# Routed experts on gathered blocks of 128 token-expert pairs instead of on all tokens

## Chip, cores and metric

The kernel runs on the 8 cores of one Trainium2 chip, one sequence of 512 tokens on each; the weights are the same for all. The metric is the device time of the slowest core in microseconds (us). The kernel before has a median of 433.49 us over 3 runs (432.38 to 433.56).

## What is computed

A block with two gated parts, per core on x of 512 tokens x 512 channels:

```python
x = x + tanh(g_xattn) * cross_attention(layernorm(x), ctx)          # 16 heads of 32
y = layernorm(x)
h = y + causal_latent_attention(rmsnorm(y, w_ln1))                  # 16 heads
xn = rmsnorm(h, w_ln2)
# mixture of experts, E = 8, two per token, I = 256, one shared expert
g = silu(xn @ Wg[e]); u = xn @ Wu[e]; expert_e = (g * u) @ Wd[e]
probs = softmax(xn @ Wgate + expert_bias); topk_p, topk_i = top_k(probs, 2)
comb = sum(one_hot(topk_i) * topk_p / sum(topk_p))                  # [token, expert]
x = x + tanh(g_ffn) * (h + shared(xn) + sum_e comb[:, e] * expert_e(xn))
```

Everything is float32. The kernel makes each product out of three TensorE products of "main" and "rest" parts (`TERMS`): a value is rounded to float32r (main, a copy on ScalarE), and what the rounding left out (rest) is the value less its main, a subtraction on VectorE or GpSimd.

## The kernel before

It is written engine by engine, each with its instructions in the order of its own program; only semaphores bind them. Both attentions come first and fill the first 278 us. This case is about what follows, the mixture of experts, `STEPS = 9` steps: step 0 is the shared expert, step n the routed expert n - 1, each over all 512 tokens.

- **SyncE** (L257 to L272) loads the raw weights of a step, gate and up beside each other (`GU = 2048` floats a partition, L265) and down (1024, L268), into two places in turn (`gu_raw`, `d_raw`), and stores the four tiles of the result at the end (L271).
- **GpSimd** multiplies gate and up by `w_ln2` (`scale_gate_up`, L358, four pieces a step) and makes the rest of the hidden values (L453).
- **ScalarE** makes the mains of the weights (`gu_main_of` L609, `d_main_of` L615), silu (L660) and the main of the hidden values (L664).
- **VectorE** makes the rests of the weights (`gu_rest_of` L886, `d_rest_of` L891), gate times up (L984), and adds each of the four token tiles to `x_tok`, times the share of the token for this expert (`add`, L973). Between step 0 and step 1 it works out the two experts of each token and their shares, from L944 to L965 (`comb`).
- **TensorE** runs `wide(n, 0)` (gate), `wide(n, 1)` (up), each 24 products of 512 columns, and `down(n - 1)`, 24 more, all recorded at L51, the line of the helper `split_sum`. In step 0 it also runs the router's `logits` (L1340) and turns them (L1370). `keep_clock` (L1032) puts products nobody reads into short waits ahead of the experts.

All eight banks of PSUM, the memory that TensorE writes, are in use: four for gate and up, four for the tiles of `down`.

## Time and profile before

| | |
|---|---|
| median of 3 runs | 433.49 us |
| the profiled execution, its own time | 433.46 us |
| its span on the slowest core, core 7, from first to last instruction | 431.7 us |
| what lies around the span | 1.8 us |
| spans of the eight cores | 429.0 to 431.7 us |
| TensorE busy | 404.4 us, 94% of the span |
| VectorE / ScalarE / GpSimd busy | 236.3 / 157.9 / 174.8 us |
| moved by DMA | 26.7 MB |

A span covers one core. The time of an engine is the sum of its instructions, without its waits. A matmul's row has the stretch in which it was in flight, so that the mean of one can be longer than the distance to the next; the distance is the stretch of a run of them divided by their count.

### The profile page before, as it was taken

What the parts mean: (1) busy time and instruction counts of PE and PEld (TensorE: products, weight loads), DVE (VectorE), ACT (ScalarE), POOL (GpSimd) and SP (SyncE); (2) the same over time, 40 slices, a digit from 0 to 9 for tenths busy, and PEclk for the clock granted to TensorE, in tenths of its full rate; (3) what the DMA queues carried; (4) which work ended last, traced back from release to release, by engine and by line L of the source; (5) the groups of instructions that cost most, each with busy time, mean ns of one, the idle gap of its engine ahead of it and who ended that gap; (6) DMA issues with size and microseconds to landing.
All of it is one profiled execution on the core that took longest, in us unless ns stands there. A gap on an engine that the chain in (4) does not pass through costs nothing.

```text
span 431.7 us, 7139 instructions; the slowest of 8 cores (429.0 to 431.7 us)
## 1 busy us (share of the span) xinstructions
PE 404.4 (94%) x3030; PEld 280.8 (65%) x3030; DVE 236.3 (55%) x395; ACT 157.9 (37%) x207; POOL 174.8 (40%) x168
## 2 busy tenths in 40 slices
PE   2789999999997899999999998999999999999996
PEld 2567664434435677775555556778888888888885
DVE  0484746778428654734455566685725635634524
ACT  1446144556671232123445342544331332332110
POOL 1248730033662251353345333755726626621201
PEclk9999999999999999999999999999999999999999
DMA  7960120003000000015000002304343033010002
GB/s 144 337 177 7 68 99 2 2 0 99 2 2 0 2 1 2 2 40 206 2 2 2 3 2 102 143 0 153 140 147 126 21 146 110 37 50 0 0 2 97
DMA packets 5599, 26.69 MB, mean 62 GB/s; under 512 B 896, under 2 KB 896, under 8 KB 3648
## 3 DMA queue, kind: packets, MB, share of 16 engines
q1 hardware_dynamic: 5328, 25.97, 18.1%
q0 software_dynamic: 240, 0.27, 0.4%
q8 instruction: 24, 0.39, 0.4%
q14 instruction: 7, 0.06, 0.0%
HBM read 25.19 MB, written 1.05 MB: 61 GB/s over the span
## 4 chain that ended last, share of the span: by engine, by line
PE 82%; DVE 6%; POOL 4%; issue 3%; ACT 2%; DMA 2%; SPq 0%; DVEq 0%; POOLq 0%; ACTq 0%
PE banks L51 46%; PE banks L1045 11%; PE banks L1053 7%; PE banks L1140 5%; PE banks L1127 5%; PE banks L1149 4%; DMA stage<-in_ctx 2%; PE banks L1057 1%; POOL arena L304 1%; ACT prob L535 1%; POOL prob L413 1%; DVE neg_max L728 1%; PE banks L1340 1%; DVE st L805 1%; DVE x_tok L802 1%
## 5 line engine op out<-in xcount | busy, mean ns | idle before, releaser
L51 PE MATMUL banks<-oT,arena 128*128 128x512 f32 (+1 forms) x456 | 100.1, 378 | 0.0
L51 PEld LDWEIGHTS banks<-oT,arena 128*128 128x128 f32 x456 | 82.4, 188 | 16.1
L728 DVE TENSOR_REDUCE neg_max<-banks 128x1 f32<-128x512 f32 (+3 forms) x128 | 69.1, 585 | 41.7 <-PE banks L1057 26.9
L535 ACT ACTIVATE prob<-banks 128x1024 f32<-128x1024 f32 (+3 forms) x64 | 54.2, 862 | 66.6 <-PE banks L1045 66.3
L1053 PE MATMUL banks<-qk 32*128 32x512 f32 (+2 forms) x384 | 60.3, 395 | 0.2
L453 POOL TENSOR_TENSOR xT<-prob,xT 128x1024 fp32r<-128x1024 f32 x9 | 21.7, 2406 | 79.7 <-ACT xT L664 79.7
L1045 PE MATMUL banks<-qk 32*128 32x512 f32 (+2 forms) x384 | 50.4, 392 | 3.5 <-DVE neg_max L728 1.7
L1045 PEld LDWEIGHTS banks<-qk 32*128 32x128 f32 x384 | 27.6, 183 | 37.2 <-issue 20.1
L51 PE MATMUL banks<-arena,xT 128*128 128x512 f32 x216 | 50.3, 389 | 0.0
L51 PEld LDWEIGHTS banks<-arena,xT 128*128 128x128 f32 x216 | 40.5, 188 | 8.4
L51 PE MATMUL banks<-xT,arena 128*128 128x512 f32 (+1 forms) x180 | 41.1, 382 | 1.8 <-ACT v L468 1.1
L984 DVE TENSOR_TENSOR prob<-banks,prob 128x1024 f32<-128x1024 f32 x9 | 11.0, 1224 | 49.2 <-PE banks L51 49.2
L1053 PEld LDWEIGHTS banks<-qk 32*128 32x128 f32 x384 | 33.5, 183 | 6.1 <-DVE neg_max L728 3.6
L51 PEld LDWEIGHTS banks<-xT,arena 128*128 128x128 f32 x180 | 31.4, 188 | 9.1 <-ACT v L468 1.9
L973 DVE SCALAR_TENSOR_TENSOR x_tok<-banks,sums,x_tok 128x512 f32<-128x512 f32 x32 | 24.0, 751 | 16.2 <-PE banks L51 15.2
L413 POOL TENSOR_SCALAR_AFFINE_SELECT prob<-prob 128x256 f32<-128x256 f32 x32 | 14.3, 452 | 43.8 <-ACT prob L535 43.6
L1140 PE MATMUL banks<-prob,ones 128*32 128x512 f32 (+3 forms) x256 | 28.8, 522 | 0.9 <-POOL prob L413 0.9
L1127 PE MATMUL banks<-prob,v 128*32 128x512 f32 (+3 forms) x256 | 28.9, 524 | 0.4 <-POOL prob L413 0.4
L664 ACT ACTIVATE xT<-prob 128x1024 fp32r<-128x1024 f32 x9 | 9.6, 1062 | 47.8 <-DVE prob L984 47.8
L358 POOL TENSOR_SCALAR stage<-stage,w 128x512 f32<-128x512 f32 x20 | 26.6, 1350 | 0.0
L1149 PE MATMUL banks<-arena,oT 128*128 128x512 f32 x96 | 23.6, 398 | 2.9 <-DVE oT L771 2.9
L751 DVE RECIPROCAL o_norm<-sums 128x128 f32<-128x128 f32 (+1 forms) x18 | 21.8, 1210 | 7.4 <-ACT sums L564 7.4
(165 smaller groups left out, 565.9 us busy)
## 6 DMA issues: line engine op xcount, KB each, us to landing
stage<-in_experts SPq DMA_DIRECT2D x5, 1024.0 KB, 6.0
v<-in_experts SPq DMA_DIRECT2D x4, 1024.0 KB, 6.0
sums<-in_experts SPq DMA_DIRECT2D x5, 512.0 KB, 3.9
stage<-in_Wq SPq DMA_DIRECT2D x2, 1024.0 KB, 5.3
prob<-in_experts SPq DMA_DIRECT2D x4, 512.0 KB, 4.1
stage<-in_ctx SPq DMA_DIRECT2D x2, 512.0 KB, 6.9
prob<-in_W_k SPq DMA_DIRECT2D x2, 512.0 KB, 11.3
x_tok<-in_x SPq DMA_DIRECT2D x1, 1024.0 KB, 13.4
```

The source lines that it names most:

```text
L51: last = pe.matmul(out, stationary(a, k), moving(b, k), start=(n == 0), stop=(n == 3 * len(chunks) - 1))
L358: last = nc.gpsimd.tensor_scalar(part, part, w2[:, k:k + 1], 1.0, ALU.mult, ALU.mult)
L453: nc.gpsimd.tensor_tensor(hT[:, n % 2, 1], hidden, hT[:, n % 2, 0].bitcast(F32), ALU.subtract).then_inc(hid_rest, 1)
L535: nc.scalar.activation(prob[:, k % 2, 2 * p:2 * p + 2, q0:], banks[:, 2 * p:2 * p + 2, at:at + T - q0], ACT.Exp, scale=(D2 if causal else ...
L728: nc.vector.tensor_reduce(neg_max_of[:, h:h + 1, t], bank[at][:, 0:(t + 1) * P if causal else T], AX_X, ALU.max, negate=True).then_inc(s.m ...
L751: last = nc.vector.reciprocal(o_norm[:, at], sum_out[:, at])
L973: nc.vector.scalar_tensor_tensor(out=x_tok[:, t], in0=banks[:, 4 + t, :], scalar=share, in1=x_tok[:, t], op0=ALU.mult, op1=ALU.add).then_i ...
L1045: return pe.matmul(to, *terms[n], start=(n == 0), stop=(n == len(terms) - 1))
L1053: return pe.matmul(to[:, 0:width], *terms[n], start=(n == 0), stop=(n == len(terms) - 1 and not causal), skip_group_check=causal)
L1127: last = pe.matmul(bank[PV_BANK][head(h), first:], v[:, k, c:c + HD], prob[:, place % 2, h, first:], start=(place == 0), stop=(place == TT ...
L1140: last = pe.matmul(bank[SUM_BANK][head(h), first:], ones[:], prob[:, place % 2, h, first:], start=(place == 0), stop=(place == TT - 1), sk ...
L1149: product = pe.matmul(bank[out_bank[t]], oT[:, a_, g, t * P:(t + 1) * P], w[:, b_, g, :], start=(g == 0 and n == 0), stop=(g == G - 1 and ...
```

## The change

The shared expert stays as it is, over all tokens, but in halves of 256 tokens. The routed experts are computed for the pairs (token, expert) that the router chose, 1024 on each core. The pairs of one expert are put into blocks of 128; `SLOTS = 15` blocks are enough for any choice (eight experts, 1024 pairs), and 15 are always computed, empty places standing for 128 rows of zeros behind the 512 tokens.

1. **Routing.** From the one-hot rows of the two chosen experts, TensorE counts how many pairs stand before each (`ranks`), VectorE makes of this the block and the place of each pair, TensorE turns that with `rows_and_shares` into the token and share of each place of each block (`row_at`, `share`), and VectorE works out whose weights the seven blocks beyond an expert's first use (`over_from`). ScalarE, VectorE and GpSimd each load the seven numbers into registers (`value_load`, in the order TENSOR_LOAD). Eleven constants for it are made on GpSimd in the causal attention (`route_constants`).
2. **Rows.** The normalised rows, times `w_ln2`, are stored to `rows_of_y` in memory by ScalarE's queue. For each block GpSimd issues an indirect DMA that gathers 128 rows of 2 KB (`gather`), TensorE turns them (`turn_rows`), and main and rest are made.
3. **A block.** `gate_up` is 12 products of 512 columns (rows stationary, gate and up beside each other moving), in two parts of 6; silu and product are over 256 elements; two transposes (`turn_hidden`), main and rest of 256 elements, and `s_down`, 6 products of 512. VectorE multiplies with the share (`take_rows`), and an indirect DMA that adds in memory (`scatter`) puts the 128 rows onto `out`. Each scatter waits for the one before it.
4. **Weights.** All eight experts' raw weights have a place of their own (`raws`, 1.5 MB each); five are loaded by the end of attention, three later. They are no longer multiplied by `w_ln2`. Main and rest are made once per block, into two places in turn: mains on ScalarE (2 x 1024 for gate and up, 1024 for down), gate and up's rest on VectorE, down's rest on GpSimd.
5. **Result.** ScalarE's queue stores the four tiles of `x_tok` after the shared expert; the scatters add to them.

The core of the diff (constants, places of buffers and names of semaphores left out):

```diff
-STEPS = E + 1
+SLOTS = 2 * E - 1
+ORDER = (4, 0, 1, 2, 3, 5, 6, 7)
...
@@ GpSimd
+        def rest_of_down(i, raw):
+            pool.wait_ge(s_d_main, SEEN + i + 1)
+            w = expert_w[(i + 1) % 2]
+            nc.gpsimd.tensor_tensor(w[:, 1, GU:WE], raw[:, GU:WE], w[:, 0, GU:WE].bitcast(F32),
+                                    ALU.subtract).then_inc(s_d_rest, 1)
+        def gather(i):
+            slot = (ORDER[i] if i < E else i)
+            if i >= 2:
+                pool.wait_ge(s_turned, SEEN + i - 1)
+            nc.gpsimd.indirect_dma_start(picked[i % 2], None, rows_of_y,
+                                         bass.IndirectOffsetOnAxis(row_at[:, slot:slot + 1], 0)
+                                         ).then_inc(picked_in[i % 2], 16)
+        def scatter(i):
+            slot = (ORDER[i] if i < E else i)
+            pool.wait_ge(s_taken, SEEN + i + 1)
+            if i:
+                pool.wait_ge(scattered, 16 * i)
+            nc.gpsimd.indirect_dma_start(out, bass.IndirectOffsetOnAxis(row_at[:, slot:slot + 1], 0),
+                                         row_out[i % 2], None, compute_op=ALU.add).then_inc(scattered, 16)
...
+        hidden_rest(0)
+        pool.wait_ge(y_stored, 16)
+        pool.wait_ge(zeros_out, 32)
+        pool.wait_ge(rows_ready, SEEN + 1)
+        gather(0)
+        hidden_rest(1)
+        gather(1)
+        pool.wait_ge(over_ready, SEEN + 1)
+        starts = [nc.gpsimd.value_load(over_from[0:1, n:n + 1], min_val=0, max_val=(E - 1) * WE) for n in range(E - 1)]
+        for i in range(SLOTS):
+            if i == 2:
+                pool.wait_ge(stored, TT * 16)
+            if i >= 2:
+                scatter(i - 2)
+            if i + 2 < SLOTS:
+                if i:
+                    gather(i + 2)
...
@@ ScalarE
+        s_gu_mains(1, raw_of(ORDER[1]))
+        s_main_of(0)
+        for t in range(TT):
+            act.wait_ge(added, t + 1)
+            act.dma_start(out[t * P:(t + 1) * P], x_tok[:, t]).then_inc(stored, 16)
+        act.wait_ge(over_ready, SEEN + 1)
+        starts = [nc.scalar.value_load(over_from[0:1, n:n + 1], min_val=0, max_val=(E - 1) * WE) for n in range(E - 1)]
+        for i in range(SLOTS + 1):
+            if i:
+                s_silu_of(i - 1)
+            if i and i + 1 < SLOTS:
+                s_gu_mains(i + 1, raw_for(i + 1))
+            if i:
+                sh_main_of(i - 1)
+            if i + 1 < SLOTS:
+                s_main_of(i + 1)
+            if 0 < i < SLOTS:
+                s_d_main_of(i, raw_for(i))
...
@@ VectorE
+        rest_of_rows(0)
+        rest_of_gu(1, raw_of(ORDER[1]))
...
+        starts = [nc.vector.value_load(over_from[0:1, n:n + 1], min_val=0, max_val=(E - 1) * WE) for n in range(E - 1)]
+        for i in range(SLOTS + 1):
+            if i:
+                s_hidden_of(i - 1)
+            if i and i + 1 < SLOTS:
+                rest_of_gu(i + 1, raw_for(i + 1))
+            if i >= 2:
+                take_rows(i - 2)
+            if i:
+                rest_of_hidden(i - 1)
+            if i + 1 < SLOTS:
+                rest_of_rows(i + 1)
+        take_rows(SLOTS - 1)
...
@@ TensorE
-        for n in range(STEPS):
...
+        ranks()
+        wide(1, 0, (1,))
+        wide(1, 1)
...
+        down(0)
+        down(1)
+        rows_and_shares()
+        pe.wait_ge(hid_rest, 2)
+        down(2)
+        down(3)
+        turn_rows(0)
+        for i in range(SLOTS + 1):
+            if i < SLOTS:
...
+                gate_up(i, 0)
+            if i:
+                turn_hidden(i - 1)
+            if i + 1 < SLOTS:
+                turn_rows(i + 1)
+            if i < SLOTS:
+                gate_up(i, 1)
+            if i:
+                s_down(i - 1)
```

How the instructions stand, at three places. TensorE before, from the second half of the shared expert's gate to the routed experts: a `MATMUL` on `oT` is a product of gate or up, one on `xT` a product of down, L1370 turns the logits. The last two rows repeat for each further expert.

```order
L51 MATMUL banks<-oT,arena 128x256 x24
L1370 MATMUL banks<-ident,o_norm 128x8 x4
L51 MATMUL banks<-oT,arena 128x512 x72
L51 MATMUL banks<-arena,xT 128x512 x24
L51 MATMUL banks<-oT,arena 128x512 x48
```

TensorE after, from the shared expert's last two down tiles into the loop of blocks (L1702 is gate and up, L1715 turns the hidden values, L1690 the gathered rows, L53 is down; the last four rows are the rest of one turn of the loop):

```order
L1681 MATMUL banks<-spare,v 128x30 x8
L53 MATMUL banks<-arena 128x512 x12
L1690 MATMUL banks<-ident,v 128x128 x4
L1702 MATMUL banks<-arena 128x512 x6
L1690 MATMUL banks<-ident,v 128x128 x4
L1702 MATMUL banks<-arena 128x512 x12
L1715 MATMUL banks<-ident,o_norm 128x128 x2
L1690 MATMUL banks<-ident,v 128x128 x4
L1702 MATMUL banks<-arena 128x512 x6
L53 MATMUL banks<-arena,turned_parts 128x512 x6
```

Later the 12 products of L1702 that end one block and begin the next have a down row between their two sixes. Where 72 products stood for an expert there are now 18 products and 6 transposes for a block.

VectorE after, from the last results of the routing to the first block (L1252 is the rest of the gathered rows, L1247 that of gate and up, L1277 and L1283 the shared expert's additions):

```order
L1238 TENSOR_SCALAR over_from<-spare 128x7
L1277 SCALAR_TENSOR_TENSOR x_tok<-banks,tgf,x_tok 128x512 x2
L1252 TENSOR_TENSOR arena<-banks,arena 128x512
L1247 TENSOR_TENSOR arena<-raws,arena 128x1024 x2
L1283 SCALAR_TENSOR_TENSOR x_tok<-banks,tgf,x_tok 128x512 x2
L1286 TENSOR_LOAD over_from
L1286 ISA x2
```

The last two rows come seven times, and only behind them stands the rest of the second block's rows.

GpSimd after, the first two blocks' rows in the loop and the third's DMAs (L541 is down's rest, L559 the scatter, L549 the gather):

```order
L541 TENSOR_TENSOR arena<-raws,arena 128x1024
L549 DMA v<-rows_of_y,row_at 128x512 x2
L541 TENSOR_TENSOR arena<-raws,arena 128x1024
L559 DMA out<-sums,row_at 640x512
L549 DMA v<-rows_of_y,row_at 128x512
```

Such rows stand where the scaling of L358 and the rest of L453 stood for an expert; from the third block on, a scatter and a gather are issued ahead of each subtraction.

## Rows read from the trace of the kernel before

**Rows 1.** The page, parts 1 and 2: busy time, and TensorE's granted clock in 40 slices.

```profile
PE 404.4 (94%) x3030; PEld 280.8 (65%) x3030; DVE 236.3 (55%) x395; ACT 157.9 (37%) x207; POOL 174.8 (40%) x168
...
PEclk9999999999999999999999999999999999999999
```

**Rows 2.** Chain that ended last, 270 us to the end: start us, us, what.

```profile
277.92 2.87 PE banks L51 x24
280.79 2.78 PE banks L1340 x12
283.57 2.88 PE banks L51 x24
...
286.79 141.69 PE banks L51 x624
...
428.51 0.75 DVE x_tok L973
```

**Rows 3.** The same stretch by engine: us, busy us (count), PEclk.

```profile
core 7: us, PE busy (x) PEld busy (x) DVE busy (x) ACT busy (x) POOL busy (x), PEclk, DMA share, GB/s
...
303.00:429.30 126.30, 125.47 (x554) 103.57 (x552) 60.88 (x57) 33.98 (x28) 48.24 (x29) 1.00 0.20 71
```

**Rows 4.** Groups by form, ScalarE: out<-in shapes, count, busy us, mean ns, idle before.

```profile
L615 ACT ACTIVATE arena<-sums 128x1024 fp32r<-128x1024 f32 x5 | 5.3, 1060 | 7.3 <-PE banks L51 7.3
L460 ACT ACTIVATE qk<-banks 128x512 fp32r<-128x512 f32 x8 | 4.8, 599 | 17.1 <-PE banks L51 17.1
...
L535 ACT ACTIVATE prob<-banks 128x256 f32<-128x256 f32 x8 | 3.0, 384 | 13.9 <-PE banks L1045 13.9
...
L660 ACT ACT_TABLE_LOAD x1 | 1.3, 1283 | 0.0
```

**Rows 5.** Groups by form, VectorE.

```profile
L973 DVE SCALAR_TENSOR_TENSOR x_tok<-banks,sums,x_tok 128x512 f32<-128x512 f32 x32 | 24.0, 751 | 16.2 <-PE banks L51 15.2
...
L891 DVE TENSOR_TENSOR arena<-prob,arena 128x1024 fp32r<-128x1024 f32 x4 | 4.9, 1213 | 0.0
...
L842 DVE TENSOR_TENSOR oT<-banks,oT 128x512 fp32r<-128x512 f32 x4 | 2.7, 687 | 1.1 <-ACT oT L633 1.1
...
L771 DVE TENSOR_TENSOR oT<-o_norm,oT 128x128 fp32r<-128x128 f32 x8 | 2.4, 297 | 0.4 <-ACT oT L479 0.4
...
L962 DVE TENSOR_SCALAR sums<-expert,sums,pick 128x8 f32<-128x8 f32 x8 | 1.6, 284 | 0.0
```

**Rows 6.** VectorE's rest of 2048 elements, L886: ns min/median/max.

```profile
L886 DVE TENSOR_TENSOR arena<-stage,arena x5: 2277/2801/2857, 258.7 to 391.1; 128x2048 fp32r<-128x2048 f32 x5
```

**Rows 7.** Groups by form, GpSimd; its DMA row is the issue alone.

```profile
L453 POOL TENSOR_TENSOR xT<-prob,xT 128x1024 fp32r<-128x1024 f32 x9 | 21.7, 2406 | 79.7 <-ACT xT L664 79.7
...
L413 POOL TENSOR_SCALAR_AFFINE_SELECT prob<-prob 128x256 f32<-128x256 f32 x32 | 14.3, 452 | 43.8 <-ACT prob L535 43.6
...
L325 POOL TENSOR_TENSOR oT<-o_norm,oT 128x512 fp32r<-128x512 f32 x6 | 7.7, 1282 | 5.9 <-ACT oT L472 5.8
...
L302 POOL DMA_DIRECT2D sums<-in_b_proj x1 | 0.5, 536 | 0.0
```

**Rows 8.** GpSimd's scaling of 512 elements, L358: ns min/median/max.

```profile
L358 POOL TENSOR_SCALAR stage<-stage,w x20: 682/702/3787, 228.7 to 377.6; 128x512 f32<-128x512 f32 x20
```

**Rows 9.** Instructions in order, 276 to 306 us: small products and the router's first steps.

```profile
277.19 2.69 POOL L358 TENSOR_SCALAR v<-v,w 128x512 f32<-128x512 f32 x4
...
277.27 0.66 PE L1324 MATMUL banks<-ident,prob 128*128 128x128 f32 x4 [0.18 <-POOL prob L444]
...
279.20 4.51 DVE L928 SCALAR_TENSOR_TENSOR x_tok<-stage,tgf,x_tok 128x512 f32<-128x512 f32 x4
279.86 6.54 POOL L358 TENSOR_SCALAR stage<-stage,w 128x512 f32<-128x512 f32 x4
...
286.38 0.41 PE L1370 MATMUL banks<-ident,o_norm 8*128 8x8 f32 x4
...
286.83 0.39 DVE L944 TENSOR_TENSOR sums<-banks,ebias 128x8 f32<-128x8 f32 x4 [0.91 <-PE banks L1370]
...
288.43 0.18 DVE L953 CAST sums<-index 128x32 f32<-128x32 uint32 x1
...
288.72 0.17 DVE L956 TENSOR_SCALAR pick<-pick 128x4 f32<-128x4 f32 x1
288.93 0.17 DVE L957 RECIPROCAL pick<-pick 128x4 f32<-128x4 f32 x1
```

**Rows 10.** DMAs: queue, count, KB each, median us from issue to landing.

```profile
out<-x_tok SPq DMA_DIRECT2D x4, 256.0 KB, 2.1
...
sums<-in_b_proj POOLq DMA_DIRECT2D x1, 256.0 KB, 3.8
```

**Rows 11.** Another core, core 2, in the span's first stretches: us, busy us (count), PEclk.

```profile
core 2: us, PE busy (x) PEld busy (x) DVE busy (x) ACT busy (x) POOL busy (x), PEclk, DMA share, GB/s
0.00:10.00 10.00, 3.65 (x16) 3.16 (x16) 2.07 (x9) 3.07 (x5) 1.49 (x9) 1.00 0.75 177
10.00:20.00 10.00, 7.53 (x26) 6.10 (x27) 4.91 (x9) 3.38 (x7) 2.51 (x2) 0.83 1.01 354
```

561 lines of the change are left out of this document (409 added, 152 removed).

## The prediction

> **What bounds the kernel now.** I read the page first: TensorE is busy 94% of the span, the next engine 55%, and its granted clock is full in every slice [rows 1]. Then the chain of waits behind the attentions: from 277.92 us to 428.5 us it is one engine, TensorE, without a gap; the shared expert's first products and the logits, then 624 products in 141.69 us, one each 0.227 us [rows 2]. By engine the same stretch shows 125.5 of 126.3 us busy on TensorE, and 61, 34 and 48 us on VectorE, ScalarE and GpSimd [rows 3]. So until the last additions every microsecond of this phase is TensorE's. The last output lands 2.1 us after its issue [rows 10]. From 277.9 us to the span's end at 431.7 are 153.8 us, and only these can change by much. A routed expert is 72 products, 16.3 us; eight are 131 us.
>
> **What goes.** The eight experts' 131 us leave TensorE. The chain then becomes the routing, a pipeline of 15 blocks, and its tail. I set the times of after against the same zero.
>
> **Head, 277.9 to 311.0.** TensorE has the shared expert (about 16.9 us), logits 2.8, some small products 3: it could be done at about 300. The chain is the routing instead. (1) Logits are turned at 285.4, half a gate half sooner than now. From the first addition to the conversion of the indices ten small VectorE instructions take 1.6 us [rows 9]; with the conversion and the three one-hot steps at 0.2 to 0.28 each, the one-hots stand at 287.7. (2) The counting products write a bank that the first silu must have read; ahead of silu stand the exponential and a table load of 1.28 [rows 4], so it ends at 288.4. Eleven products between 0.10 and 0.165 us each [rows 9] end at 289.9. (3) Dependent small steps on VectorE are 0.21 us apart now [rows 9]; the new ones have up to 192 elements, I take 0.25. Seven of them, the first half's product (0.69 [rows 5]), 19 more and the second half's product: 298.3; the eight products for rows and shares run beside it. (4) Two more steps give the row numbers at 299.5. GpSimd issues the first gather (1.0, below), then the rest of the second hidden half (1.28 [rows 7]): 301.8. TensorE, waiting since about 297, does the last two down tiles (12 x 0.227) and turns the gathered rows (0.66 [rows 9]): 305.2; their copy 0.60 [rows 4] and rest 0.69 [rows 5]: 306.6. (5) VectorE then makes the next weights' rests (2 x 1.21 [rows 5]) and the last two additions (2 x 0.75 [rows 5]): with handoffs 311.0. That is 33.1 us.
>
> **Register loads.** Seven on each of three engines, and the second block's copy and rest stand behind them on ScalarE and VectorE. No row has one. Below, the router's VectorE step of 0.21 us; above, an outright trip through memory by DMA, 2.1 us [rows 10], each. I take 0.54, GpSimd's issue of a DMA [rows 7], also a sequencer's work: 3.8 us, ends 1.5 and 14.7. The Trainium skill (DMA: Bandwidth & Descriptors, Latency and other measured facts) gives a register load from a tensor a floor of about 600 ns; by it seven would be 4.2 us, 0.4 more; no row here shows it.
>
> **First period, 5.2 us** from there: copy 0.60, rest 0.69, then TensorE's 12 products and six transposes, with handoffs: 320.0.
>
> **Period of a block.** TensorE: 18 x 0.227 + 6 x 0.165 = 5.1 us. ScalarE: three copies of 1024 at 1.06, one of 512 at 0.60, silu and a copy of 256 at 0.38 [rows 4]: 4.5. VectorE: gate and up's rest 2.42 (2.28 to 2.86 for 2048 in one [rows 6]), rows' rest 0.69, take_rows 0.60, two of 256 elements between 0.30 and 0.69, 0.42 each [rows 5]: 4.6, at most 5.0. GpSimd: 2.41 [rows 7] and two DMA issues d: 2.4 + 2d. All near each other, so the order decides. From the end of a block's gate_up on TensorE: down of the block before 1.36, half a gate_up 1.36, two transposes 0.33, four 0.66, the other half 1.36: 5.08. ScalarE: silu to 0.45, gate and up's copies to 2.6, then it waits for the two transposes (3.05), copies to 3.5, waits for the four (3.71), copies to 4.35, down's copy to 5.45; only then the next silu. That is a loop of 5.45; VectorE's runs to 5.7 from a start at 0.45 and fits. With a few handoffs of 0.05 I take **5.6 us**. Thirteen more: 72.8, to 392.8.
>
> **The DMAs of GpSimd.** A gather's issue d: below, 0.54 of a plain one of 128 rows [rows 7]; above, 2.41, GpSimd's largest instruction in this loop [rows 7]. I take 1.0, nearer to the plain one, since only the addresses are new. Then GpSimd needs 4.4 of 5.6 us and is hidden; that cover ends at d = 1.6. A scatter from issue to landing: below 2.1, a store of the same 256 KB; above 5.9, that and 3.8 us of GpSimd's own load of 256 KB [rows 10], since it also reads what it adds to. I take 4.5, above the middle, since it both reads and writes there. Each waits for the one before, at the head of GpSimd's queue; behind it stand the next gather and down's rest of 1024, which TensorE's down needs two periods after that block's turn began. It is hidden as long as it is below the period.
>
> **Tail, 8.9 us.** silu 0.38, product 0.42, two transposes 0.33, copy 0.38, rest 0.42, down 1.36, take_rows 0.60, scatter 4.5, handoffs 0.5: 401.7.
>
> **What I cost at little.** In the attentions 2.2 us of constants on GpSimd and a 1.06 us copy on ScalarE lie in 43.8 us that GpSimd waits ahead of its masking [rows 7] and 13.9 us that ScalarE waits ahead of its short exponentials [rows 4]; uncovered they would be 3.3. The loads of raw weights go on while SyncE has nothing else. GpSimd's scaling of routed weights, 9 x 4 passes before, goes, and was hidden. **Clock:** TensorE now waits some 4 us at 298 and 8 at 311. Another core, after a stretch in which it was busy 3.65 of 10 us, shows 0.83 of the full clock in the next, so a part of it at 1.2 GHz; in the stretch before it had the full clock [rows 11]. At 1.2 GHz the first period would be 3.7 longer; between 0 and 3.7 I take 2.
>
> **Sum.** 401.7 + 2 = 403.7 span; with the 1.8 around it **405.5 us**, against 433.46 of the profiled execution, which is the median's 433.49. That is 28 less.
>
> **Rivals.**
> *TensorE still bounds.* If the loads take 0.2 each and the waits overlap, the period is TensorE's 5.1: 13 x 0.5, 2.3 and 2 us less, 394.7. For it: every other sum is below 5.1. Against it: ScalarE's two waits for transposes in each period.
> *GpSimd becomes the bound.* At d = 2.1 the period is 6.6, 13 us more, and 2 us in head and tail: 420. For it: it does three long things in a row, each period. A scatter of 5.9 instead gives a period of 5.9 and 411. Against it: the plain issue is 0.54.
> *GpSimd locked out by VectorE: slower than before.* Scaling four pieces took GpSimd 2.69 us at 277.19, and 6.54 at 279.86, while VectorE was adding two SBUF operands; single ones are 0.68 alone and up to 3.79 [rows 8, 9]. If issues are stretched by the same 5.4, d is 2.9, the period 8.2: 33.8 + 4 more, 443. It decides from d = 2.7, a period of 7.7. Against it: the subtraction of 1024 is 2.4 us at any time. The Trainium skill (SBUF — State Buffer, Who interferes with whom) says that only VectorE's two-port modes, copies and scalings within SBUF, keep GpSimd from writing descriptors, and that tensor_tensor takes only the reading side, by inference. By that rule the loop has no such instruction, only the routing has eight, and d stays, 405.5; by the rows alone it can go to 443.
> *It does not shrink with the choice.* 15 blocks run always, so the change does what it says whatever the tokens choose; no time of its own.
>
> **How the numbers follow.** Forecast's mechanism, periods of 5.3 to 6.1, 0.63; TensorE's bound 0.08; GpSimd's or the scatters' bound with less than 7.7, 0.18; slower 0.10; no change 0.01. So faster 0.89, within 0.3% (1.3 us, about what a measurement of this kernel can tell) 0.01, slower 0.10. The range leaves out the slow rival and the ends of the loads' cost: 394 to 424.
>
> **What would show it.** The distance of one block's first gate_up product to the next: 5.6. TensorE busy about 5.1 of it. The stretch without products ahead of the second block: some 8 us; VectorE's rest of the second block's rows at about 315. GpSimd's gather row: 1.0; scatter to landing 4.5. Granted clock: full but for that stretch. I am wrong if the period is over 6.1, if the row numbers come later than 302, or if the attentions' end moves from 277.9.

## The result: slower, by four per cent

The changed kernel takes 451.75 us (median of 4, 449.51 to 452.8), the kernel before 433.48 on the same chip: a ratio of 1.0421 (95% interval 1.0375 to 1.0466). The prediction, 405.5 with a range of 394 to 424, gave this side a chance of 0.10; its mechanism was not the one that I had named there. The profiled execution's span is 449.3 us (core 5), all cores lie between 446.3 and 449.3. In some executions the cores of one die run at a lower granted clock and the time is longer; ratios compare only executions without this, while the medians given are over all (in e6, where it matters most, 435.89 would be 435.08 without).

The page of the changed kernel, parts 1 and 2; both lines answer to [rows 1]:

```profile
PE 375.6 (84%) x2876; PEld 254.8 (57%) x2876; DVE 261.5 (58%) x445; ACT 180.7 (40%) x266; POOL 202.9 (45%) x192
...
PEclk9899999999998999999999989968897978986896
```

TensorE is no longer the bound, but nothing else is at its limit either: an order of waits sets the time. Its clock, full before, is lower behind the attentions, and not only in waits. By windows (us, busy us of PE, PEld, DVE, ACT, POOL, PEclk, DMA share, GB/s), two stretches of the head and two of the loop:

```profile
291.33:296.20 4.87, 4.87 (x23) 4.87 (x24) 0.00 (x0) 0.44 (x1) 0.00 (x0) 0.50 0.32 117
...
296.00:303.00 7.00, 7.00 (x39) 6.96 (x40) 5.32 (x21) 1.58 (x2) 1.30 (x1) 0.64 0.01 2
...
345.00:362.00 17.00, 13.21 (x53) 10.57 (x52) 11.47 (x13) 9.38 (x14) 10.28 (x7) 0.80 0.40 64
...
379.00:396.00 17.00, 12.15 (x52) 9.57 (x51) 13.51 (x14) 9.38 (x14) 11.20 (x8) 0.90 0.43 67
```

The silu of each block, L829, marks the pipeline's beat. Timeline of ScalarE, the second, third, fourth and last block (start us, us, engine line op, out<-in, idle before and releaser):

```profile
330.54 0.38 ACT L829 ACTIVATE o_norm<-banks 128x256 f32<-128x256 f32 x1
335.32 0.38 ACT L829 ACTIVATE o_norm<-banks 128x256 f32<-128x256 f32 x1
347.65 0.38 ACT L829 ACTIVATE o_norm<-banks 128x256 f32<-128x256 f32 x1 [1.01 <-PE banks L1702]
...
430.75 0.38 ACT L829 ACTIVATE o_norm<-banks 128x256 f32<-128x256 f32 x1
```

The sum had the second block's silu at 320.0, the last one at 392.8 and the end at 401.7. So of 47.6 us, 10.5 were lost ahead of 330.54, 27.4 in thirteen periods (7.71 us each, 5.6 predicted; one of them 12.3, behind 335.32), and 9.7 behind 430.75 (18.6 against 8.9).

**The head.** Timeline, 275 to 322 us; the first three rows answer to [rows 9]:

```profile
275.77 5.96 POOL L572 TENSOR_TENSOR prob<-prob,w_of 128x512 f32<-128x512 f32 x4
281.69 5.04 POOL L575 TENSOR_TENSOR arena<-raws,arena 128x2048 fp32r<-128x2048 f32 x1
...
277.79 9.49 DVE L1137 SCALAR_TENSOR_TENSOR x_tok<-stage,tgf,x_tok 128x512 f32<-128x512 f32 x4
287.20 1.21 DVE L1141 TENSOR_TENSOR arena<-sums,arena 128x1024 fp32r<-128x1024 f32 x1
288.34 0.18 DVE L1165 TENSOR_TENSOR sums<-banks,ebias 128x32 f32<-128x32 f32 x1
```

The four base additions took 4.51 us before, beside the scaling by GpSimd. Now GpSimd has multiplications and a subtraction with two operands beside them, and they take 9.49. The turned logits wait behind them and the rest of L1141.

```profile
291.33 0.64 PE L1668 MATMUL banks<-spare 128*128 128x32 f32 x2 [4.34 <-ACT prob L854]
291.78 2.71 PE L1671 MATMUL banks<-spare,ones_row 128*128 128x8 f32 x12
294.34 1.85 PE L1673 MATMUL banks<-spare,ones_row 128*128 128x8 f32 x8
...
307.47 0.17 DVE L1232 SCALAR_TENSOR_TENSOR row_at<-banks,spare 128x15 uint32<-128x15 f32 x1
...
310.98 4.61 PE L53 MATMUL banks<-arena 128*128 128x512 f32 x12 [3.76 <-POOL arena L566]
...
321.26 0.96 PE L1690 MATMUL banks<-ident,v 128*128 128x128 f32 x4 [2.16 <-DMA v<-rows_of_y,row_at]
```

The counting products are 11 in the program and 22 rows in the trace, and they take 4.9 us where I had 1.5. TensorE had stood still for 4.34 us before them, and its granted clock in them is 0.50, the lower of its two levels (1.2 GHz). The row numbers stand at 307.47, eight later than predicted, and the last two down tiles take 4.61 instead of 2.72. The second block's gather, issued at 311.10, is turned at 321.26, ten later.

**The loop.** Two periods, timeline 376 to 393 us:

```profile
376.76 1.59 POOL L559 DMA_INDIRECT out<-sums,row_at  x1 [3.17 <-DVE sums L1272]
...
378.63 0.99 POOL L549 DMA_INDIRECT v<-rows_of_y,row_at  x1 [0.27 <-issue]
...
379.63 2.41 POOL L541 TENSOR_TENSOR arena<-raws,arena 128x1024 fp32r<-128x1024 f32 x1
379.85 4.42 DVE L1247 TENSOR_TENSOR arena<-raws,arena 128x1024 fp32r<-128x1024 f32 x2 [0.62 <-ACT arena L806]
...
383.70 0.66 PE L1690 MATMUL banks<-ident,v 128*128 128x128 f32 x4 [1.77 <-DMA v<-rows_of_y,row_at]
...
387.30 4.50 DVE L1247 TENSOR_TENSOR arena<-raws,arena 128x1024 fp32r<-128x1024 f32 x2 [0.63 <-ACT arena L806]
...
391.73 0.74 DVE L1272 TENSOR_SCALAR sums<-banks,share 128x512 f32<-128x512 f32 x1
...
392.75 1.59 POOL L559 DMA_INDIRECT out<-sums,row_at  x1 [2.02 <-DVE sums L1272]
```

Two things are seen. First, GpSimd's queue: the gather of 378.63 stands behind the scatter of 376.76, which stands behind take_rows (L1272) of an older block. TensorE gets the rows at 383.70, 5.1 us after the issue, and waits. From there run half a gate_up, silu, copies, the rests, take_rows, and the next scatter but one, at 392.75: 16.0 us for two blocks. Second, VectorE's pair of rests L1247: 2 x 1.21 [rows 5] were expected; beside GpSimd's subtraction L541 it takes 4.42 and 4.50, and take_rows stands behind it.

The waits, 335 to 430 us (us in total, times, longest):

```profile
POOL out L559 <- DVE sums L1272: 30.1, 10, 3.7
...
PE banks L1690 <- DMA v<-rows_of_y,row_at: 22.5, 8, 4.3
```

**The tail.** The chain that ended last, 425 us to the end:

```profile
424.88 4.86 DMA out<-sums,row_at
...
435.82 4.72 DMA out<-sums,row_at
...
441.30 1.56 POOL out L559
```

Four scatters, each waiting for the one before (issued at 424.88, 430.53, 435.82 and 441.30), end the kernel; my tail had one. Behind the last landing stands a row DRAIN of GpSimd, at the program's end: in the changed kernel, then in the one before (ns min/median/max, first and last start us).

```profile
L67 POOLq DRAIN  x1: 3008/3008/3008, 446.0 to 446.0; - x1
```

```profile
L65 POOLq DRAIN  x1: 3019/3019/3019, 420.0 to 420.0; - x1
```

It is as long in both, but before it lay under the products, which ran to 428.5, and now it stands at the end. Of the 9.7 us that the tail is too long, 4.3 are the last rows' wait for the scatter before (take_rows ends at 437.0), 3.0 are this drain, and 1.9 lie between silu and take_rows.

### The profile page after: what moved, and what is told of

It is laid out like the page before. It is cut to its first block, busy times and chain, and to the rows that moved or that the text cites. A ratio compares the mean times of both kernels' runs of the same rounds, so it can differ in the third digit from the quotient of the medians.

```text
span 449.3 us, 7153 instructions; the slowest of 8 cores (446.3 to 449.3 us)
## 1 busy us (share of the span) xinstructions
PE 375.6 (84%) x2876; PEld 254.8 (57%) x2876; DVE 261.5 (58%) x445; ACT 180.7 (40%) x266; POOL 202.9 (45%) x192
## 4 chain that ended last, share of the span: by engine, by line
PE 55%; DVE 13%; DMA 10%; issue 7%; POOL 6%; ACT 5%; ACTq 1%; DVEq 1%; POOLq 0%; SPq 0%
PE banks L53 15%; PE banks L1355 10%; PE banks L1363 7%; DMA v<-rows_of_y,row_at 6%; PE banks L1450 5%; PE banks L1437 5%; PE banks L1459 4%; PE banks L1702 3%; DMA out<-sums,row_at 3%; DVE arena L1247 3%; DVE x_tok L1137 2%; DMA stage<-in_ctx 2%; POOL out L559 2%; ACT arena L806 1%; PE banks L1690 1%
## 5 line engine op out<-in xcount | busy, mean ns | idle before, releaser
L1702 PE MATMUL banks<-arena 128*128 128x512 f32 x180 | 55.0, 447 | 3.4 <-DVE arena L1252 3.4
L1247 DVE TENSOR_TENSOR arena<-raws,arena 128x1024 fp32r<-128x1024 f32 x28 | 47.8, 1748 | 6.7 <-ACT arena L806 6.7
L1702 PEld LDWEIGHTS banks<-arena 128*128 128x128 f32 x180 | 37.1, 214 | 11.9 <-DVE arena L1252 4.3
L53 PE MATMUL banks<-xT,arena 128*128 128x512 f32 (+1 forms) x180 | 41.1, 382 | 1.8 <-ACT v L616 1.1
L541 POOL TENSOR_TENSOR arena<-raws,arena 128x1024 fp32r<-128x1024 f32 x15 | 37.5, 2499 | 10.0 <-ACT arena L815 8.6
L559 POOL DMA_INDIRECT out<-sums,row_at x15 | 23.9, 1590 | 37.3 <-DVE sums L1272 30.1
L53 PEld LDWEIGHTS banks<-xT,arena 128*128 128x128 f32 x180 | 31.4, 188 | 9.2 <-ACT v L616 1.9
L53 PE MATMUL banks<-arena,turned_parts 128*128 128x512 f32 x90 | 29.0, 468 | 3.5 <-issue 2.3
L1690 PE MATMUL banks<-ident,v 128*128 128x128 f32 x60 | 11.2, 317 | 24.7 <-DMA v<-rows_of_y,row_at 24.7
L806 ACT ACTIVATE arena<-raws 128x1024 fp32r<-128x1024 f32 (+2 forms) x29 | 29.9, 1084 | 0.0
L53 PEld LDWEIGHTS banks<-arena,turned_parts 128*128 128x128 f32 x90 | 21.2, 239 | 10.0 <-issue 2.5
L822 ACT ACTIVATE arena<-banks 128x512 fp32r<-128x512 f32 x15 | 9.0, 598 | 43.6 <-PE banks L1690 34.6
```

The source lines that it names most:

```text
L53: last = pe.matmul(out, stationary(a, k), moving(b, k), start=(n == 0), stop=(n == 3 * len(chunks) - 1))
L541: nc.gpsimd.tensor_tensor(w[:, 1, GU:WE], raw[:, GU:WE], w[:, 0, GU:WE].bitcast(F32), ALU.subtract).then_inc(s_d_rest, 1)
L806: nc.scalar.activation(w[:, 0, at], raw[:, at], ACT.Copy).then_inc(s_gu_main, 1)
L1247: nc.vector.tensor_tensor(w[:, 1, at], raw[:, at], w[:, 0, at].bitcast(F32), ALU.subtract).then_inc(s_gu_rest, 1)
L1702: last = pe.matmul(bank[i % 2], pT[i % 2][:, a_, k], w_[:, b_, 2 * k * I:2 * (k + 1) * I], start=(k == 0 and n == 0), stop=(k == KC - 1 an ...
```

## The experiments

Times are medians; the ratio is to the kernel before on the same chip. The chip of e5 to e8 ran that one in 437.37 us, those of the other groups (e1 to e4, e9 to e12, e13 to e15, e16 to e18) in 432.9 to 433.5, so ratios are compared within a group first. What a version leaves out: e8, e12, e15 and e18 leave what lies in the second array out of the result, e10 the sum, e11 the rest of down's weights, e16 and e18 three experts' weights.

| run | edit | us | ratio (95%) |
|---|---|---|---|
| e1 | A: gather ahead of the scatter | 446.88 | 1.0292 (1.0248 to 1.0335) |
| e2 | B: down's rest on VectorE | 447.38 | 1.0292 (1.0242 to 1.0342) |
| e3 | A, B | 435.6 | 1.0051 (1.0036 to 1.0065) |
| e4 | C: ScalarE's register loads earlier | 449.79 | 1.0371 (1.035 to 1.0391) |
| e5 | A, B, D: router ahead of the base additions | 432.07 | 0.9886 (0.9855 to 0.9917) |
| e6 | A, B, C, E: late raw loads behind the second gather | 435.89 | 0.9942 (0.9914 to 0.997) |
| e7 | A to E | 430.59 | 0.9834 (0.9802 to 0.9866) |
| e8 | A to E, scatters into two arrays, not merged | 416.88 | 0.9531 (0.9502 to 0.956) |
| e9 | the same, merged | 427.37 | 0.986 (0.9808 to 0.9912) |
| e10 | A to E, scatters that don't add | 413.12 | 0.9538 (0.9521 to 0.9555) |
| e11 | down's rest a scaling of one operand | 446.89 | 1.0303 (1.0279 to 1.0327) |
| e12 | two arrays alone, not merged | 447.36 | 1.0303 (1.0281 to 1.0325) |
| e13 | A to D, late loads behind the stores | 433.66 | 1.0015 (1.0001 to 1.0029) |
| e14 | late loads behind the stores, alone | 449.9 | 1.0406 (1.0379 to 1.0433) |
| e15 | e13 with two arrays, not merged | 418.42 | 0.9664 (0.9648 to 0.968) |
| e16 | A to E without the late loads | 427.74 | 0.9881 (0.9864 to 0.9899) |
| e17 | A to D, two of three late loads behind the stores | 427.53 | 0.9876 (0.9858 to 0.9894) |
| e18 | e16 with two arrays, not merged | 410.37 | 0.9461 (0.9435 to 0.9486) |

### The loop: e1 to e3

```diff
+            if i + 2 < SLOTS:
+                if i:
+                    gather(i + 2)
             if i == 2:
                 pool.wait_ge(stored, TT * 16)
             if i >= 2:
                 scatter(i - 2)
-            if i + 2 < SLOTS:
-                if i:
-                    gather(i + 2)
```

> One edit: in GpSimd's loop the gather of block i + 2 is issued ahead of the scatter of block i - 2. Theory Q (the gather stands in GpSimd's queue behind a scatter that waits for take_rows, and lands 5 us later, so that two blocks are tied in one loop of some 16 us): that loop opens, TensorE's waits for the gather (24.7 us of the after trace) go, and the period falls from 8.1 us to VectorE's own sum with its stretched rests, 0.42 + 4.4 + 0.74 + 0.41 + 0.69 and handoffs, about 7.2; 12 to 14 us less, 438 to 440 us. Rival S (the scatters, each waiting for the one before, set the period): no change, 451 us. Rival C (TensorE's low clock sets it): a few us at most.

B takes down's rest from GpSimd (and with it GpSimd's register loads):

```diff
@@ VectorE
             if i:
                 s_hidden_of(i - 1)
+                rest_of_down(i - 1, raw_for(i - 1))
```

> One edit: the rest of down's 1024 weights is made on VectorE behind the product of the block before, not on GpSimd; the order of gather and scatter stays. Theory V (VectorE's two-operand subtractions stand still while GpSimd's subtraction runs, 4.4 us a pair in place of 2.4): the pair is 2.4 us always, one more subtraction of 1.2 is added. In the two-block loop that takes 4.5 + 0.5 down to 2.4 + 1.2, so the period goes from 8.1 to about 7.6: 6 to 8 us less, 444 us. If the stretch came from the issue of the indirect DMAs, the pair stays at 4.4 and the kernel gets slower by some 10 us.

> Both edits. Theories Q and V together: VectorE's sum is 0.42 + 1.2 + 2.4 + 0.74 + 0.41 + 0.69, with handoffs 6.2 us a period; 13 periods less by 1.9 each, 425 to 428 us, faster than before. Rival S: not below 445. If only Q holds, as e1 or slower by the added 1.2 a period.

By the ratios each alone gives some 5.6 us, both together 16.0. For B 6 to 8 had been expected, for A 12 to 14, and for both a kernel at 425 to 428, so A and the pair fell short. In e1 the thirteen periods are 10.4 us shorter, but the head is longer and the stretch behind the last silu is 3.3 longer. GpSimd of e1, timeline:

```profile
377.83 2.96 POOL L541 TENSOR_TENSOR arena<-raws,arena 128x1024 fp32r<-128x1024 f32 x1
380.95 1.80 POOL L549 DMA_INDIRECT v<-rows_of_y,row_at  x1 [0.16 <-issue]
383.96 1.59 POOL L559 DMA_INDIRECT out<-sums,row_at  x1 [1.21 <-DVE sums L1272]
385.01 2.95 POOL L541 TENSOR_TENSOR arena<-raws,arena 128x1024 fp32r<-128x1024 f32 x1
```

With the gather out of the way a loop between the two engines is left, 7.2 us long: the subtraction holds VectorE's pair (5.33 us there), take_rows stands behind the pair, the scatter behind take_rows and the next subtraction behind the scatter. With B alone the pair is 2.35 us in every period, and two blocks still take 15.3 us (silu at 379.67 and 394.92) because of the gather. Only both give a short period, 5.83 us in the mean of all fourteen. What bounds it then stands first in the waits of e3, 335 to 430 us:

```profile
POOL out L552 <- DMA out<-sums,row_at: 42.4, 14, 4.0
```

Fourteen scatters, each behind the landing of the one before: 4.7 to 6.6 us from issue to landing and 0.77 to the next issue, 6.06 from one to the next. This chain is why e3 missed 428: its last silu comes 21.8 us sooner than in the changed kernel, but 23.9 us still lie behind it, not 18.6. The scatter's issue takes 1.55 to 3.34 us there, since VectorE's subtractions lie beside it (more on this at e18). The last four scatters, without them, stand 5.4 apart.

### The head: e4 to e7

C, on ScalarE:

```diff
         s_gu_mains(1, raw_of(ORDER[1]))
+        act.wait_ge(over_ready, SEEN + 1)
+        starts = [nc.scalar.value_load(...) for n in range(E - 1)]
         s_main_of(0)
```

D, on VectorE (the four base additions, L1137, leave their old place):

```diff
         nc.vector.tensor_tensor(pick[:, 4], pick[:, 3], pick[:, 1], ALU.mult)
+        for t in range(TT):
+            nc.vector.scalar_tensor_tensor(out=x_tok[:, t], in0=y[:, t], scalar=tgf[:, 1:2], in1=x_tok[:, t],
+                                           op0=ALU.mult, op1=ALU.add).then_inc(base_ready, 1)
```

E, on SyncE:

```diff
         sp.wait_ge(hid_rest, 2)
+        sp.wait_ge(picked_in[1], 16)
         load_raw(5)
```

> One edit: ScalarE loads its seven registers before it copies the first block's rows, in the time in which it waits for them, not behind the stores of the four tiles. Theory: its loads (4.3 us, 321.0 to 325.4) stand ahead of the second block's copy; 4 us less, 447.5 us. Rival: the copy waits for the second gather, which lands late in any case (321.3), and the gain is 1 us or none.

> On e3: VectorE's four base additions (two operands in SBUF, 9.5 us in the after trace beside GpSimd's two-operand work, 4.5 before the change) stand behind the router's first steps, in the time in which VectorE waits for the counting products. Theory: the router starts at about 284 instead of 288.3, the row numbers and all behind them come 3 to 4 us earlier, 432 us. Rival: the router's own two-operand steps stand still until GpSimd's rest of 2048 ends at 286.7, and the counting products wait for silu in any case; 1 to 2 us.

> On e3: ScalarE's register loads ahead of the first block's copy (e4 alone gave 2 us of 4.3), and the raw weights of the last three experts are loaded only when the second block's rows are there. Theory: the second gather lands in 5 us, not 10 (it ran beside 4.5 MB of weights and the stores), the second block's turn comes at 317 and not at 321, and with the register loads out of the way silu of the first block at 321 to 322, not 327.4: 4 to 6 us less, 430 us. Rival: the stores of the result (1 MB) delay the gather as much, 2 us or less.

> Both, so all five edits: the sums of e5 and e6 on e3, 435.6 less 3.5 less 5, 426 to 428 us, faster than before by 1.4%. Rival: they overlap, since both shorten the same wait for the second block, 431.

By the ratios C is worth 2.2 us, where 4 had been expected, with intervals that overlap. D is the larger: between e6 and e7, within one group, it gives 1.08%, 4.7 us. C and E together give 0.52%, 2.3 us, between e5 and e7, not the 4 to 6 expected of them, again with overlapping intervals. The profiled cores show why. Counted from the shared expert's first product, the second silu of e6 comes 2.8 us sooner than that of e3 (53.8 and 56.6), but the first scatter no sooner (62.7 and 62.4), for it waits for stores that now lie beside the loads, and behind it follow the serial scatters. So e7 is at 430.59, as its rival said (431), and not at 426 to 428.

The additions are 2.73 us for four where GpSimd is idle. But GpSimd's subtraction now lies beside the router itself; VectorE of e5, a row over 4 elements a partition:

```profile
284.56 1.75 DVE L1155 TENSOR_TENSOR pick<-sums 128x4 f32<-128x4 f32 x1
```

0.16 us of work took 1.75 and ended with GpSimd's subtraction (281.69 + 4.60 = 286.29). e7 is a complete kernel and takes 1.7% less than the kernel before.

### The serial scatters: e8, e9, e10, e12

```diff
-            if i:
-                pool.wait_ge(scattered, 16 * i)
-            nc.gpsimd.indirect_dma_start(out, bass...
+            if i >= 2:
+                pool.wait_ge(scattered[i % 2], 16 * (i // 2))
+            nc.gpsimd.indirect_dma_start((out, other)[i % 2], bass...
```

e9 also stores zeros to `other` early, and ends with `nc.gpsimd.dma_start(out[0:T], other[0:T], accum_op=ALU.add, ...)`. e10 is e7 with `compute_op=ALU.add` left out. e12 has the edit above and no other.

> On e7: blocks are scattered in turn into the result and into a second array, each waiting only for the one before of its own array; the two are not added together, so what the second array holds is left out of the result. Theory S2 (in e3 the chain of scatters, 6.1 us from one issue to the next, took over as the bound of the period, 5.9, and it makes the tail): the period falls to VectorE's 5.9 or a little less, and the tail loses one landing, 5 us: 5 to 8 us below e7. Rival: VectorE bounds e7 as much, and only the tail's 5 us go.

> The version with all five edits and two arrays, now complete: the second array is set to zero early, and one DMA of 1 MB adds it to the output behind the last scatter. If the serial scatters were what bound the version with one array, all of that gain stays but for the price of the merge, which lies at the end with nothing beside it: its issue, and a landing between 4.9 us (what an adding scatter of 256 KB takes) and some 10. So 416.9 + 6 to 11, a ratio to before of 0.966 to 0.978. Rival: the merge, and the stores of zeros beside the first loads, eat the gain: 0.983 (the version with one array) or more.

> All five edits with one array, but each scatter writes its rows instead of adding them (the output leaves out the sum). If the landing of 4.9 us is the reading and adding at the destination, a plain scatter lands in about 2.5 to 3 us, no scatter waits any longer, and the time is that of two arrays: period 5.3, ratio 0.953. Rival: the landing is the cost of 128 separate rows whatever is done with them: landing over 4, period 6.0, ratio 0.98.

> The changed kernel with only the second array added (its sum is left out of the output). If the loop there is bound by the gather behind the scatter that waits for take_rows, the landing of 4.9 us lies under a period of 7.5, and only the last four scatters, which come 5.5 apart, gain: 2 to 4 us, ratio 1.033 to 1.037. Rival: the serial scatters bind it already, as they do in the version with all edits: 12 to 15 us less, 1.01.

In e8 the gain is 3.0% within its group, 13 us, where 5 to 8 had been expected. The steady period falls to 5.33, but only 4.7 us of the gain are there at the last silu (401.43, in e7 406.17). The larger part is behind it, 13.8 us for 23.9: the serial scatters of e7 lagged behind the blocks, and their chain, 14 steps of 6.12 us from 336.61 to 422.31, set its end. e12 is right in that the serial scatters did not bind the changed kernel's loop; its 5 us, a little over the expected 2 to 4, lie mostly in the tail (14.6 us behind the last silu, 18.6 before). e9's loop is e8's to 0.1 us, but its end is not. GpSimd of e9, the last row of the timeline, and what is recorded of its transfer:

```profile
413.62 0.94 POOL L594 DMA_DIRECT2D out<-other  x1 [4.76 <-DMA out<-sums,row_at]
...
DMA to landing us min/median/max: 8.0/8.0/8.0
```

The merge lands after 8.0 us (8.0 to 11.6 over the eight cores), and the span ends at 425.1, 3.5 us later, with GpSimd's drain between. Behind the last silu lie 23.5 us, in e8 13.8: most of what two arrays give, the merge takes back. 427.37 us lie at the upper end of the expected 423 to 428; the ratio, 0.986, lies above the expected one, which came from e8's slower chip.

In e10 the theory held. The scatter's transfer on core 5:

```profile
DMA to landing us min/median/max: 2.7/2.8/5.0
```

The other four cores for which the trace has such landings show a median of 2.7 to 2.8 us too, where adding ones have 4.8 to 5.0 (e8, the changed kernel). So the reading and adding makes the landing long, and not the 128 separate rows. A plain scatter lies under the period, and the ratio is e8's. By windows of e10 (us, busy us of PE, PEld, DVE, ACT, POOL, PEclk, DMA share, GB/s), first core 4:

```profile
362.00:379.00 17.00, 17.00 (x75) 13.96 (x74) 16.51 (x23) 12.89 (x19) 8.99 (x7) 0.81 0.29 94
```

and core 7:

```profile
362.00:379.00 17.00, 16.25 (x77) 12.58 (x78) 17.00 (x24) 13.31 (x21) 8.92 (x7) 1.00 0.30 94
```

Core 4 is bound by TensorE, at 0.81 of the clock: six products of 512 columns take 1.58 us, not 1.36, and four periods from 360.11 to 382.38 are 5.57 each. Core 7 has the full clock and is bound by VectorE, which in these versions carries down's rest too: 5.33 us.

### What holds VectorE up: e11

```diff
-            nc.gpsimd.tensor_tensor(w[:, 1, GU:WE], raw[:, GU:WE], w[:, 0, GU:WE].bitcast(F32),
-                                    ALU.subtract).then_inc(s_d_rest, 1)
+            main = w[:, 0, GU:WE].bitcast(F32)
+            nc.gpsimd.tensor_scalar(w[:, 1, GU:WE], main, ssq[:, 2, 0:1], 1.0, ALU.mult, ALU.mult).then_inc(s_d_rest, 1)
```

> The changed kernel, with GpSimd's subtraction for down (two operands) replaced by a scaling of the 1024 mains (one operand; the rest of down's weights is left out). If only a GpSimd instruction with two operands holds VectorE up, VectorE's pair for gate and up is 2.4 us in every period, and the time is that of the kernel with down's rest on VectorE: ratio 1.03. If any GpSimd instruction that works in SBUF does, the pair is longer by about the GpSimd instruction, some 1.4 us, where the two meet, and the time stays between: 1.033 to 1.042.

Timeline of e11, VectorE, and GpSimd (two rows each from the same stretch):

```profile
365.38 2.36 DVE L1247 TENSOR_TENSOR arena<-raws,arena 128x1024 fp32r<-128x1024 f32 x2 [0.52 <-ACT arena L806]
...
371.07 3.91 DVE L1247 TENSOR_TENSOR arena<-raws,arena 128x1024 fp32r<-128x1024 f32 x2 [0.64 <-ACT arena L806]
```

```profile
363.10 1.11 POOL L542 TENSOR_SCALAR arena<-arena,ssq 128x1024 fp32r<-128x1024 f32 x1 [1.45 <-ACT arena L815]
...
371.63 1.14 POOL L542 TENSOR_SCALAR arena<-arena,ssq 128x1024 fp32r<-128x1024 f32 x1
```

A single operand is enough. A pair with no such instruction in it takes 2.36 us, one around a scaling of 1.14 takes 3.91: 1.55 more (others 2.95 and 3.76). With the subtraction of 2.4 us inside, the changed kernel's pairs were up to 2.6 longer. The added time goes with the length of GpSimd's instruction, as if the pair stood still for it. The time is e2's, as the first theory said, though its reason fell: the held pair is shorter, since the instruction is.

### The gap behind the fourth block: e13 to e18

In the changed kernel, e2, e4, e7, e8, e9 and e11 one silu comes 11 to 12.3 us after the one before (335.32 to 347.65 in the changed kernel); in e1, e3, e5, e6 and e10 none comes more than 8.9 behind. The next gather stands behind the first scatter, and that one waits for the stores of `x_tok`. GpSimd of e7, timeline:

```profile
336.61 1.82 POOL L553 DMA_INDIRECT out<-sums,row_at  x1 [9.51 <-DMA out<-x_tok]
```

The last of the stores landed 15.7 to 17.3 us after its issue in the changed kernel, e7 and e10, beside three raw loads of 1.5 MB; before, a store of this size took 2.1 [rows 10].

```diff
         sp.wait_ge(hid_rest, 2)
+        sp.wait_ge(stored, TT * 16)
         load_raw(5)
```

> All five edits, but SyncE's last three loads of raw weights (4.7 MB) wait until the four stores of x_tok have landed. In the version with five edits those stores took 17 us from issue to landing and the third block's gather 9.6 us, beside the loads; the first scatter waited for the stores until 336.6, and the fifth block's silu came 11.1 us after the fourth's instead of 5.3. If the loads are the cause, the stores land in some 3 us, that gap closes, and as the serial scatters of 6.1 us follow one after the other from the first one on, the whole gain stays: 5 to 8 us, 422 to 426, ratio 0.966 to 0.973. Rival: the stores are late because of ScalarE's queue or of each other, the gap stays and the late weights add to it: 0.983 or more.

> The changed kernel with only this edit. The gap there is 335.32 to 347.65, 12.3 us for one block. If the loads cause it, it closes to some 7, and the gather of the second block (11.2 us) lands sooner: 5 to 9 us less, ratio 1.022 to 1.031. Rival: 1.04, no change.

> The five edits, the loads behind the stores, and two arrays whose sum is not merged (the output leaves out the second one): every cause that was found is removed. If they are all, the first silu comes at 319, periods are 5.4 from the first to the last, 14 of them 76 us, and a tail of 13: 408, with 1.8 around it 410, ratio 0.937 to 0.947. What is then left to the predicted 405.5 is the clock and VectorE's extra 1.2 us a period. Rival: another wait takes the place of the stores' and the time stays near 416.9, ratio 0.953.

All three missed. Chain of waits of e13, 312 to 365 us:

```profile
329.27 14.43 DMA out<-sums,row_at
```

The stores now land in 3.8 us (median), and the first scatter takes 14.43, since the loads now run beside it. The stall had only moved, from plain stores, for which one scatter waits, to a scatter for which all others wait. e16 takes the loads away (16 columns are left of each; the blocks that would need them, and the last seven, compute with weights that are there); e17 is e7 without E, and with this line:

```diff
         sp.wait_ge(gu_rest, 1)
+        sp.wait_ge(stored, TT * 16)
         load_raw(6)
```

> All five edits, and the three late loads of raw weights cut to 16 columns each, the blocks of those experts and the last seven computing with weights that are already there (the output is not the experts' sum). Moving the loads had moved the stall with them, from the stores to the first scatter (14.4 us) and a gather. If it is their 4.7 MB beside the small transfers, with them gone the stores and gathers land in 3.5 to 5 us, the first scatter goes at 329 instead of 336.6, no silu is 11 us after the one before, and as serial scatters of 6.1 follow from there the time is 6 to 9 less than with the loads: 421 to 425, ratio 0.965 to 0.975. Rival: the stall comes from the first scatter or the switch between queues themselves, and stays: 0.983.

> All five edits, with the late loads spread: the first goes at once, beside the shared expert's last tiles, the other two behind the stores. A complete version. By bandwidth alone the three take 15 us wherever they stand; here 5 of them lie where only a gather is due, so stores by 321 and the first scatter at 329, but slowed to some 10 by the second and third load. Between the version with five edits (0.983) and the one without the loads (0.965 to 0.975): 0.975 to 0.985. Rival: as with all three behind the stores, 1.00, since a slow scatter holds up all the following ones.

> As the one without the late loads, and with two arrays that are not merged (the output leaves out the second, too). Every cause found is out. First silu at 319, fourteen periods of 5.4 to 5.6 (VectorE now has 5.9 us of work in a block, or TensorE at 0.8 of its clock), 76 to 79, and a tail of 13: span 408 to 411, median 410 to 413, ratio 0.945 to 0.953. If something else is still hidden, it stays at 416.9, 0.953 or above, with a gap that no load explains.

e14 gains nothing because in the changed kernel the first scatter (336.87) also waits for take_rows, which a stretched pair of VectorE delays to 336.0; in e14 the stores have landed long before and it goes at 338.39, behind take_rows. Only with A and B do the stores come last by much. For the version with A to E it was the loads' bytes: in e16 no silu is more than 7.3 us after the one before. e17, which is complete, has e16's time within 0.3 us: where the loads are spread over the stretch in which nothing indirect is urgent, they cost nothing. The first scatter goes at 331.09 there instead of 336.61 in e7. That is what counts, and not the gap itself: in e3, e5, e6, e7, e16 and e17, all with A, B and one array, the span ends 92.7 to 94.5 us after the first scatter's issue, with the gap or without it, since the chain of serial scatters runs from there to the end. But the gain was smaller than I expected in both. The serial scatters follow at 5.3 to 6.4 us each in e16, and the one right behind the first took 8.26 to land, 4.89 of it GpSimd's issue. VectorE's subtractions lay beside that issue; e16, timeline:

```profile
336.65 1.22 DVE L1242 TENSOR_TENSOR arena<-raws,arena 128x1024 fp32r<-128x1024 f32 x1
336.73 4.89 POOL L554 DMA_INDIRECT out<-sums,row_at  x1 [1.02 <-DMA out<-sums,row_at]
...
337.79 2.36 DVE L1236 TENSOR_TENSOR arena<-raws,arena 128x1024 fp32r<-128x1024 f32 x2
```

The issue begins 0.08 us after the first of three subtractions, which end at 340.15, and is 3.3 us longer than 1.59. Between e7 and e17, measured on different chips, medians say 3.1 us for e17 and ratios 1.8 us against it; this pair is not settled.

e18 accounts for the rest. Its loop beats at 5.31 us. Timeline of e18, the row that repeats for each block and what lay beside it:

```profile
336.48 1.60 POOL L554 DMA_INDIRECT other<-sums,row_at  x1 [0.27 <-issue]
...
337.16 1.23 DVE L1243 TENSOR_TENSOR arena<-raws,arena 128x1024 fp32r<-128x1024 f32 x1
...
338.29 2.37 DVE L1237 TENSOR_TENSOR arena<-raws,arena 128x1024 fp32r<-128x1024 f32 x2
338.35 3.17 POOL L544 DMA_INDIRECT v<-rows_of_y,row_at  x1 [0.27 <-issue]
```

Here the holding goes the other way. The gather's issue begins 0.06 us after VectorE's pair, and lasts 3.17 instead of 0.98: 2.2 more, the length of the pair. The scatter's issue, which began before VectorE's first subtraction, kept its 1.60, and didn't lengthen that one (1.23) either. The same is seen at e16's second scatter.

## Why the prediction was wrong, step by step

- **The attentions' end: right in that the constants were covered.** It is not later: the shared expert begins at 276.27, 1.6 us before 277.92. Cores of one run differ by as much (274.9 to 277.9 before). As the sum began at 277.9, the head took 1.6 us more than the 10.5 that the times show.
- **Head, step 1: wrong, the first step that failed.** I took the logits' turn for the start of the router and didn't look at what VectorE had ahead of it once GpSimd's neighbours changed: 9.49 us for 4.51. Start 288.34, predicted 285.4.
- **Step 2: mis-sized.** 22 product rows for 11, and a low clock: 4.9 us, not 1.5. **Steps 3 and 4: 1.6 too short**, 11.2 us from the counts to the row numbers (296.3 to 307.47), 9.6 predicted; and there the sum is wrong too, for its terms as listed give 298.3 for the row numbers and not 299.5. The down tiles cost 1.9 more, at a granted clock of 0.61, the gather beside the raw loads 5 (without them no gather of e16 took over 5.2).
- **Register loads: right.** Seven took 3.95 us on ScalarE (321.38 to 325.33), and follow each other 0.53 apart; 3.8 was taken. The floor of about 600 ns that the Trainium skill gives (DMA: Bandwidth & Descriptors, Latency and other measured facts) is a little above that, so the measured 0.53 decides. VectorE's ran beside its work.
- **Gather's issue and scatter's landing: right.** 0.98 (taken 1.0) and 4.5 to 5.1 (4.5) in the changed kernel. A scatter's issue was 1.59 and I had taken one d for both: GpSimd had 5.0 us of work a period, not 4.4.
- **Period: wrong, the step that decides.** I walked TensorE's, ScalarE's and VectorE's order, and of GpSimd's queue only asked whether down's rest came in time. The step that failed is this overlap: the gather behind the scatter was not followed to its landing. Its rows are needed a period after, and by then 1.6 + 0.3 + 5.1 us have gone since take_rows of a block two older. That is a loop over two blocks, 16.0 us long. e1 to e3 show it as one of two causes.
- **VectorE's instruction lengths: wrong.** 1.21 each came from rows that had at most GpSimd's one-operand scalings of 512 elements beside them, and there it was GpSimd that was longer (four scalings 5.8 us, not 2.7). The pair takes up to 4.9 us beside its subtraction of 1024, 3.4 in the mean of all fourteen, and not 2.42. The same [rows 8, 9] from which I built the rival of a locked-out GpSimd show VectorE's additions too, 4.51 us for what takes 2.73 alone (e5); I read them for GpSimd alone. The rival put the price at the wrong engine for this kernel: the gather's issue kept its 0.98 as median. In the versions with B part of that price is there, as scatters or gathers with an issue of up to 4.9 us. The rule of the Trainium skill (SBUF — State Buffer, Who interferes with whom) that VectorE's instructions with two operands in SBUF contend with GpSimd's reads is what e2 and e11 show here, with VectorE as the one that waits. Its inference that such instructions leave the writing of descriptors alone does not hold for e18's gathers: 3.17 us for 0.98. An indirect DMA reads its row numbers from SBUF, which might bring it under the first rule; no run separates the two.
- **Scatters "hidden as long as they are below the period": wrong.** The sum had a landing of 4.5 and no handoff. With the handoff of 0.77 they are 5.3 to 5.5 apart even where nothing lengthens their issue, and 6.06 in the mean of e3, above the predicted 5.6. With the first two faults out they bind: e3 and e7 are that kernel. It is the rival of 411, and e3, with the faults of head and tail still in, says 435.6.
- **Tail: mis-sized, 9.7 us.** Scatters queue at the end (4.3), GpSimd's drain of 3.0 us is no longer covered, and the way from silu to take_rows took 1.9 more.
- **Clock: right in kind, too small.** 2 us taken. Below the full clock were not only the waits' stretches but also whole stretches of the loop, 0.80 and 0.90 in the changed kernel. In e3 and e18, where the waits for the gather are gone or short, the profiled cores have 1.00 through the loop. What the clock alone cost inside the two-block loop was not measured apart.

With every cause out that was found, e18 stands against the sum so: second silu at 325.46 (320.0), thirteen periods 68.9 us (72.8), tail 14.2 (8.9), span 408.5 (403.7 with the clock). So the pipeline that I had predicted can run, with a beat even shorter than mine, but the changed kernel isn't it; and e18 leaves out the three late loads and a merge that cost e9 some 10 us. Of the 5.3 that its tail is over mine, 3.0 are GpSimd's drain.

Open: what decides which of the two engines stands when both have instructions on SBUF operands, VectorE as in the changed kernel or GpSimd as in the scalings before; whether e7 or e17 is the faster; and why TensorE on core 4 had 0.81 of its clock through e10's whole loop, without a pause, while core 7 had it all.

## What to carry to other kernels

Follow each DMA from its place in the queue through its landing to the instruction that needs it, and close the loop over as many periods as buffers: a transfer whose issue is cheap and whose landing is short still binds if it is queued behind a result of the same pipeline. Take a VectorE duration only from a row with the same neighbours on GpSimd, and look which of the two engines is longer in it than alone. And where products go, what they covered becomes the kernel: here 131 us of them went, and routing, serial adds in memory, held instructions and bulk loads beside small transfers, with the products that are left, brought 149.
